# Causal attention in a fused two-layer kernel: probabilities scaled on GpSimd, another order of the units, first projections among the feed-forward products

**Trace summary.** The page is one execution under the profiler, slowest core; times in us unless marked ns, Lnnn a source line. Parts: engine busy times, 40 slices in busy tenths (PEclk is TensorE's granted clock), DMA queues, the critical chain, the costliest instruction groups (busy, mean ns, idle before and its releaser), DMA issues. The chain is left out here.

```text
span 1878.9 us, 30671 instructions
## 1 busy us (share of the span) xinstructions
PE 1802.8 (96%) x11306; PEld 1104.0 (59%) x11306; DVE 1331.6 (71%) x2282; ACT 931.9 (50%) x1915; POOL 465.8 (25%) x175
## 2 busy tenths in 40 slices
PE   7879999999999999999999999996989999999995
PEld 4535555555555555555555555554557667767765
DVE  5446666666666666666666666663799999999994
ACT  2134455545544545554454455543655665665551
POOL 2100000000000000000000000001487987978785
PEclk9979999999999999999999999998999999999997
DMA  7000000000000000000000000001000000000000
GB/s 160 0 1 1 1 1 1 1 1 1 1 1 1 1 1 1 1 1 1 1 1 1 1 1 1 1 1 46 1 1 7 1 6 7 1 7 6 7 1 12
DMA packets 30020, 13.65 MB, mean 7 GB/s; under 512 B 17050, under 2 KB 29364, under 8 KB 29876
## 3 DMA queue, kind: packets, MB, share of 16 engines
q1 hardware_dynamic: 29876, 11.70, 2.7%
HBM read 9.60 MB, written 2.10 MB: 6 GB/s over the span
## 5 line engine op out<-in xcount | busy, mean ns | idle before, releaser
L418 DVE TENSOR_REDUCE neg_max<-pair 128x1 f32<-128x256 f32 (+7 forms) x512 | 358.7, 752 | 136.5 <-PE pair L664 91.2
L311 ACT ACTIVATE slots<-flip 128x512 f32<-128x512 f32 x256 | 149.7, 598 | 441.9 <-PE flip L678 441.8
L338 ACT ACTIVATE probs<-pair,neg_max 128x128 f32<-128x128 f32 (+5 forms) x448 | 330.3, 751 | 40.6 <-PE flip L678 33.3
L658 PE MATMUL pair<-qk_sb 64*128 64x512 f32 (+3 forms) x1536 | 327.5, 531 | 5.9 <-ACT probs L338 5.0
L678 PEld LDWEIGHTS flip<-ident,probs 128*128 128x128 f32 x2048 | 223.5, 141 | 151.4 <-issue 119.8
L1034 POOL MEMSET earlier<- 128x64 f32 x1 | 0.2, 151 | 1235.7 <-POOLq L231 1235.7
L678 PE MATMUL flip<-ident,probs 128*128 128x128 f32 x2048 | 294.3, 279 | 2.5 <-ACT slots L311 1.9
L401 DVE COPY slots<-flip 128x512 f32<-128x512 f32 x256 | 169.9, 685 | 140.0 <-PE flip L678 136.3
L710 PE MATMUL accum<-slots,v_sb 128*64 128x512 f32 (+3 forms) x1024 | 234.8, 538 | 1.2 <-ACT slots L311 0.8
L658 PEld LDWEIGHTS pair<-qk_sb 64*128 64x128 f32 x1536 | 120.4, 188 | 107.6 <-issue 66.0
L1090 POOL TENSOR_TENSOR prod<-ks,qs 128x1024 f32<-128x1024 f32 (+3 forms) x32 | 180.1, 5628 | 5.5 <-DVE qs L1429 5.0
(11 more groups left out here) (173 smaller groups left out, 2756.9 us busy)
## 6 DMA issues: line engine op xcount, KB each, us to landing
x<-in_L_attn_x SPq DMA_DIRECT2D x4, 512.0 KB, 5.1
out<-x SPq DMA_DIRECT2D x8, 256.0 KB, 2.3
slow_sb<-in_L_attn_w_slow SPq DMA_DIRECT2D x3, 512.0 KB, 8.0
w_qk<-in_L_attn_qkv_w SPq DMA_DIRECT2D x2, 512.0 KB, 7.4
w_sb<-in_L_ffn_W SPq DMA_DIRECT2D x1, 1024.0 KB
w_v<-in_L_attn_qkv_w SPq DMA_DIRECT2D x1, 512.0 KB, 7.5
bv_bc<-in_L_attn_qkv_b SPq DMA_DIRECT2D x1, 512.0 KB, 7.4
outw_sb<-in_L_attn_out_w SPq DMA_DIRECT2D x1, 512.0 KB, 6.9
```

What stands on the lines that cost most here:

```text
L311: act.activation(slot_rows(step, h, f), flips[bank][:].rearrange("p (k q) -> p k q", q=P), ACT.Copy).then_inc(flip_kept[bank], 1)
L338: act.activation(dst, pair[h][:, lo:hi], ACT.Exp, bias=neg_max[:, u % 2, row, h:h + 1], accum_out=row_sum[:, u % 2, row, h:h + 1]).then_in ...
L418: dve.tensor_reduce(out=neg_max[:, u % 2, row, h:h + 1], in_=pair[h][:, lo:hi], axis=AX.X, op=ALU.max, negate=True).then_inc(max_ready, 1)
L658: last = pe.matmul(pair[h][:, a:z], lhsT=q[part, P * r:P * (r + 1)], rhs=k[part, a - lo:z - lo], start=True, stop=z < hi)
```

**Old kernel.**

| | value |
|---|---|
| median of three runs | 1880.6 us |
| profiled execution, its own time | 1880.68 us |
| its span in the profile | 1878.9 us |
| TensorE (PE) busy | 1802.8 us, 96% |
| VectorE (DVE) busy | 1331.6 us, 71% |
| ScalarE (ACT) busy | 931.9 us, 50% |
| GpSimd (POOL) busy | 465.8 us, 25% |
| mean granted TensorE clock | 0.982 |

**Task.**

```python
xn = _layernorm(x, axis=-1)
x = x + _L0_attn_ref(xn, ...) + _L0_ffn_ref(xn, ...)
xn = _layernorm(x, axis=-1)
x = x + _L1_attn_ref(xn, ...) + _L1_ffn_ref(xn, ...)

# _L0_attn_ref
qkv = jnp.einsum('bse,ehd->bshd', x, qkv_w) + qkv_b
q, k, v = jnp.split(qkv, 3, axis=-1)
logits = jnp.einsum('bqhd,bkhd->bhqk', q, k) / jnp.sqrt(q.shape[-1])
logits = jnp.where(mask, logits, _large_negative_number(logits.dtype))
probs = jax.nn.softmax(logits, axis=-1)
attn = jnp.einsum('bhqk,bkhd->bqhd', probs, v)
return jnp.einsum('bqhd,hde->bqe', attn, out_w) + out_b
```

**Modification.**

- GpSimd scales each row block of the probabilities by its reciprocal, in place, and a transposition waits for that. The reciprocals are taken per row block. The spreading, transposing and copying of the reciprocals goes, and `keep_att` on ScalarE copies `accum` in place of the multiplication on VectorE.
- The order within the unit is another one on all engines, as are the banks of the transposes.
- The projections of unit 0 and the feed-forward products share one order; the pass with u = -1 goes, and the last sequence's feed-forward branch stands behind the first scores of unit 0.

```diff
@@ -155,8 +155,13 @@
     accum_at = Tally([
             ((1,), -1), ((0,), -1),
     ])
+    scaled_at = Tally([
+            ((2, 0), -1), ((3, 1), -1), ((2, 1), -1), ((7, 1), 0), ((3, 0), -1), ((7, 0), 0), ((0, 1), 0),
+            ((6, 1), 0), ((0, 0), 0), ((1, 1), 0), ((6, 0), 0), ((1, 0), 0), ((5, 0), 0), ((5, 1), 0),
+            ((4, 1), 0), ((4, 0), 0),
+    ])
     recips_at = Tally([
-            ((0,), -1), ((1,), -1),
+            ((2,), -1), ((3,), -1), ((7,), 0), ((6,), 0), ((0,), 0), ((5,), 0), ((1,), 0), ((4,), 0),
     ])
 
     ctx = ExitStack()
...
@@ -182,9 +187,7 @@
         v_sb = sb("v_sb", [P, 2, ROWS, 4 * D])
         neg_max = sb("neg_max", [P, 2, ROWS, 2])
         row_sum = sb("row_sum", [P, 2, ROWS, 2])
-        recip = sb("recip", [P, 2, GB, 2])
-        recip_x = sb("recip_x", [P, 2, GB, 2, D])
-        recip_T = sb("recip_T", [P, 2, 512])
+        recip = sb("recip", [P, 2, ROWS, 2])
...
@@ -287,7 +290,7 @@
                     pool.tensor_tensor(rstd[:, b, :], rstd[:, b, :], minus_half[:], ALU.pow).then_inc(rstd_ready, 1)
 
                 def add_bias(b):
-                    pool.wait_ge(xn_ready, b + 1)
+                    pool.wait_ge(xn_ready, min(b + 2, B))
                     pool.tensor_tensor(x1[:, b, :, :], x1[:, b, :, :],
                                        outb_bc[:].unsqueeze(1).broadcast_to([P, ROWS, E]), ALU.add).then_inc(xob_ready, 1)
 
@@ -297,6 +300,36 @@
                     deviation(b)
                     add_bias(b - 1)
                 add_bias(B - 1)
+
+                def scale(u, row, h):
+                    if done(u):
+                        return
+                    scaled_at.meet(u, row, h)
+                    lo, hi = place_of(row)
+                    part = probs_last[:, h, :] if step_of(row) == LAST else probs[:, h, step_of(row) % 2, lo:hi]
+                    pool.wait_ge(recip_ready, recips_at(u, row))
+                    pool.tensor_scalar(part, part, recip[:, u % 2, row, h:h + 1], 0.0, ALU.mult, ALU.add).then_inc(scaled, 1)
+
+                def unit(u):
+                    scale(u - 1, 2, 0)
+                    scale(u - 1, 3, 1)
+                    scale(u - 1, 2, 1)
+                    scale(u, 7, 1)
+                    scale(u - 1, 3, 0)
+                    scale(u, 7, 0)
+                    scale(u, 0, 1)
+                    scale(u, 6, 1)
+                    scale(u, 0, 0)
+                    scale(u, 1, 1)
+                    scale(u, 6, 0)
+                    scale(u, 1, 0)
+                    scale(u, 5, 0)
+                    scale(u, 5, 1)
+                    scale(u, 4, 1)
+                    scale(u, 4, 0)
+
+                for u in range(UNITS + 1):
+                    unit(u)
 
             @block.scalar
             def _(act):
@@ -338,54 +371,74 @@
                     act.activation(dst, pair[h][:, lo:hi], ACT.Exp, bias=neg_max[:, u % 2, row, h:h + 1],
                                    accum_out=row_sum[:, u % 2, row, h:h + 1]).then_inc(probs_ready, 1)
 
-                def keep_recip(u, g):
+                def keep_att(u, g):
                     if done(u):
                         return
-                    act.wait_ge(misc_made, misc_at(u, "r", g))
+                    act.wait_ge(weighed, weighed_at(u, ("first", "high")[g]))
                     if u:
...
@@ -428,26 +481,20 @@
                                       bv_bc[:, n * 2 * D:(n + 2) * 2 * D].unsqueeze(1).broadcast_to([P, 2, 4 * D]),
                                       ALU.add).then_inc(misc_kept, 1)
 
-                def invert(u, g):
+                def invert(u, row):
                     if done(u):
                         return
-                    dve.wait_ge(probs_ready, max(exps_at(u, r, h) for r in range(GB * g, GB * (g + 1)) for h in range(2)))
-                    if u:
-                        dve.wait_ge(misc_made, misc_at(u - 1, "r", g))
-                    dve.reciprocal(recip[:, g, :, :], row_sum[:, u % 2, GB * g:GB * (g + 1), :]).then_inc(recip_step, 1)
-                    dve.wait_ge(recip_step, recips_at(u, g))
-                    dve.tensor_copy(recip_x[:, g, :, :, :], recip[:, g, :, :].unsqueeze(3).broadcast_to([P, GB, 2, D])
-                                    ).then_inc(recip_ready, 1)
-
-                def normalise(u, g):
+                    recips_at.meet(u, row)
+                    dve.wait_ge(probs_ready, max(exps_at(u, row, h) for h in range(2)))
+                    dve.reciprocal(recip[:, u % 2, row, :], row_sum[:, u % 2, row, :]).then_inc(recip_ready, 1)
+
+                def keep_att(u, g):
                     if done(u):
                         return
-                    accum_at.meet(u, g)
-                    dve.wait_ge(misc_kept, misc_at(u, "r", g))
                     dve.wait_ge(weighed, weighed_at(u, ("first", "high")[g]))
                     if u:
                         dve.wait_ge(misc_made, misc_at(u - 1, "o", g))
-                    dve.tensor_tensor(att_T[:, g, :], accum[:], recip_T[:, g, :], ALU.mult).then_inc(att_kept, 1)
+                    dve.tensor_copy(att_T[:, g, :], accum[:]).then_inc(att_kept, 1)
 
                 def add_part(u, g):
                     if done(u):
@@ -459,42 +506,48 @@
                     dve.tensor_tensor(rows, misc[:].rearrange("p (r e) -> p r e", r=GB), rows, ALU.add).then_inc(misc_kept, 1)
 
                 def unit(u):
-                    keep_flip(u - 1, 2, 1, 1, 0)
-                    invert(u - 1, 0)
-                    invert(u - 1, 1)
+                    invert(u - 1, 2)
+                    invert(u - 1, 3)
+                    keep_part(u + 1, 0, 1)
+                    maximum(u, 7, 0)
                     maximum(u, 7, 1)
-                    maximum(u, 7, 0)
+                    if u == 0:
+                        add_branch(B - 1)
+                    keep_flip(u - 1, 3, 1, 1, 0)
                     keep_flip(u - 1, 3, 0, 1, 1)
-                    keep_flip(u - 1, 2, 0, 1, 0)
+                    maximum(u, 0, 0)
+                    invert(u, 7)
                     maximum(u, 0, 1)
+                    keep_values(u + 1, 0)
+                    maximum(u, 6, 0)
                     maximum(u, 6, 1)
-                    maximum(u, 6, 0)
-                    maximum(u, 0, 0)
-                    keep_part(u + 1, 0, 0)
+                    keep_flip(u - 1, 4, 0, 0, 1)
+                    keep_flip(u - 1, 4, 1, 0, 1)
+                    invert(u, 6)
+                    invert(u, 0)
+                    keep_values(u + 1, 1)
                     keep_flip(u, 0, 0, 0, 0)
-                    keep_values(u + 1, 0)
-                    keep_flip(u - 1, 4, 0, 0, 0)
-                    keep_flip(u, 0, 0, 1, 1)
-                    normalise(u - 1, 1)
                     maximum(u, 1, 1)
+                    maximum(u, 1, 0)
                     maximum(u, 5, 1)
-                    maximum(u, 1, 0)
                     maximum(u, 5, 0)
-                    keep_values(u + 1, 1)
+                    keep_part(u + 1, 1, 1)
                     keep_flip(u, 0, 1, 1, 1)
-                    keep_part(u + 1, 1, 0)
+                    invert(u, 5)
+                    invert(u, 1)
+                    keep_flip(u, 0, 0, 1, 0)
                     maximum(u, 2, 0)
+                    maximum(u, 4, 0)
                     maximum(u, 2, 1)
                     maximum(u, 4, 1)
-                    maximum(u, 4, 0)
-                    keep_flip(u, 1, 0, 1, 0)
                     keep_flip(u, 1, 1, 1, 1)
                     add_part(u - 1, 1)
-                    normalise(u - 1, 0)
-                    keep_part(u + 1, 0, 1)
+                    invert(u, 4)
+                    keep_flip(u, 2, 0, 1, 0)
+                    add_part(u - 1, 0)
                     maximum(u, 3, 0)
+                    keep_flip(u, 2, 0, 0, 1)
                     maximum(u, 3, 1)
-                    add_part(u - 1, 0)
 
                 def statistics(b):
                     dve.wait_ge(x_loaded[b], 16)
...
+                statistics(2)
+                norm(2)
+                multiply(1, 0)
+                add_branch(0)
+                multiply(1, 1)
+                keep_xnT(2)
+                multiply(1, 2)
                 dve.wait_ge(v_loaded, 32)
                 dve.wait_ge(bq_scaled, 1)
-                dve.wait_ge(ffn_added, 2 * B)
-                for u in range(-1, UNITS + 1):
+                statistics(3)
+                norm(3)
+                multiply(2, 0)
+                keep_part(0, 0, 1)
+                add_branch(1)
+                multiply(2, 1)
+                keep_values(0, 0)
+                keep_xnT(3)
+                multiply(2, 2)
+                multiply(3, 0)
+                keep_values(0, 1)
+                keep_part(0, 1, 1)
+                add_branch(2)
+                multiply(3, 1)
+                multiply(3, 2)
+                for u in range(UNITS + 1):
                     unit(u)
 
```

(227 more changed lines are left out.)

13 lines of the change are left out of this document (6 added, 7 removed).

**Predicted.** TensorE was taken to set the pace, busy for all 36.00 us of a 36 us stretch. The sum was 1880.6 - 38.6 (transposes) - 14 (start) + 13 (new waits) = 1841 us, range 1818 to 1868 us.

**After the run.** The kernel now needs 3.1% less time.

The changed kernel takes 1819.03 us (median of four runs, 1818.50 to 1819.78) beside 1877.63 us for the kernel before (median of four, 1873.88 to 1882.52); the ratio is 0.9687, with a 95% interval of 0.9663 to 0.9710. The profiled execution took 1818.95 us, its span is 1817.2 us and its mean granted TensorE clock 0.988. The gain is 58.6 us, half as much again as the 39.6 us forecast; the forecast started from 1880.6 us, so 3.0 us of the distance between 1841 and 1819.03 us are in the kernel before.

The account below looks back on a forecast made before the run.

Parts of the forecast that it names:

- 38.6 us less for transposes no longer done: Steady attention on TensorE: removing eight reciprocal transposes per unit saves their busy time, 38.1 us for 253 of 256, so 38.6 us.
- 14 us less at the start: Start, 90 to 105 us: first unit's projections moved among feed-forward products save about 9 us, a clock staying up some 5.
- 13 us more for new waits: Each unit: flips waiting for GpSimd scaling and probability buffers freed later cost an estimated 0.4 us, 13 us over 32 units.
- 9 for the projections of the first unit: Start: six projections run one by one in 15 us; among feed-forward products they cost perhaps 5 to 6, saving about 9.
- 5 for a clock that stays up: First unit: granted clock was 0.50; some 5 us more is saved if it then stays up.

**Why the forecast was right in direction and range, and wrong in three of its steps.**

The forecast was 1841 us with a range of 1818 to 1868 us, from 38.6 us less for transposes no longer done, 14 us less at the start, and 13 us more for new waits. The direction and the bottleneck held: TensorE is busy for 36.00 us of 36 on both sides. The range held by 1 us only, at its lower end. The main causes of the 58.6 us: 25 to 28 us from the 256 transposes of reciprocals that TensorE no longer does (the kernel before without its normalisation took 1851.19 us against 1876.54 us, and 28 us less than it between executions of the same mean granted clock, 0.985), 11 to 16 us from the new order and its first unit (1835.35 us with the new order, the scaling on GpSimd and the old start; 11 us by executions at a clock of 0.986), and about 16 us from the new start (1819.03 us).

The 38.6 us for the transposes were too much. The forecast took the busy time of their rows, 38.1 us for 253, as their price. Pipelined products overlap their neighbours, and what counts is how much later the next one starts: 0.44 us for four, 28 us for all. Adding 256 transposes to the changed kernel cost 27.6 us, and taking those of the reciprocals from the kernel before shortened 31 units by 26.8 us. The Trainium skill, page Perfetto Trace Analysis, section Identifying the Most-Contended Engine, calls matmul busy time no good measure of how close a kernel is to roofline, because pipelined instructions look smaller in the trace. Here too it was no good measure, but it erred the other way: one transpose has 0.151 us of busy time and added 0.108 us to the kernel.

The 0.4 us per unit for new waits, 13 us in all, were charged for something that did not come: TensorE waited about 1.3 us from 121 to 1215 us, nearly the whole attention, 0.3 us of it for GpSimd. The charge rested on a two-operand product of 2,370 ns for 1,024 columns; scaling by one scalar per partition takes 1,125 ns. The worry itself was sound: with the scaling written as a product of two tensors, 1,894 ns, the kernel took 1834.75 us, 15.7 us more. The Trainium skill, page GPSIMD Engine Reference, section Engine selection, says that GpSimd takes about twice VectorE's time for two inputs and is near line rate for one; the two forms here, 1,894 and 1,125 ns on GpSimd, go the same way, and VectorE's time for the same scaling was not measured.

The new order had no term in the sum, and is worth 10.1 us over the 31 units: the kernel before without its normalisation, with no reciprocals and no scaling at all, still took 1100.3 us for them against 1090.2 us. A unit in the middle takes 35.87 us there and 35.65 us in the changed kernel, some 7 us in all; about 3 us are in the last two units. Both kernels have 11,050 matmul records, and in the middle the difference is not a wait of TensorE, which was busy for 999.77 of 1,000 us in the one and for 970.00 of 970 us in the other; so the order of its products is what differs. What the traces show is a price for each change between three kinds of product: full 128x128 ones (transposes, projections), scores of 64 rows and weightings of 64 columns. A group of four transposes is followed after 0.44 us by more transposes, and after 0.53 to 0.58 us by a weighting; a weighting is followed after 1.01 us by transposes and by scores alike. The old order has 24 such changes per unit, the new one 22. Exchanging three pairs of neighbours in the changed kernel, so that it had 25, cost 25.6 us, of which some 13 us are not a wait; where one exchange stands alone in the timeline it costs 0.15 us. By that number two changes are 0.30 us per unit, somewhat more than the 0.22 us that separate the two orders in the middle. That the changes are the whole of it is argued, not shown, and the 3 us in the last two units were not traced further. The Trainium skill, page TensorEngine Tiling (Array Packing), section Key Properties, says that changing the tiling mode drains TensorE; the later starts agree with that, and no row shows the drain itself.

The start was put at 14 us, 9 for the projections of the first unit and 5 for a clock that stays up, where putting the old start back cost 16.3 us. The size is nearly right and its parts are not. With the old start, seven projections (the six of the first unit and one of the second) took from 89.0 to 102.5 us; in the changed kernel, six of them among the feed-forward products and one ahead of the first scores, they start 0.86 to 1.03 us before what follows them, 6.2 us in all, so about 7 us are saved. Three waits of 1.1 us for the transposed input are gone. The last feed-forward branch, 5.5 us, now stands in the wait between the first and the second scores, which begin 8.5 us apart with it and 6.7 us apart without it, so that some 3.7 us are saved. These are differences of start times; no run parted them.

The clock's 5 us hold for some executions only. With idle time filled, so that the clock stayed at 1.00, the old start took 1835.75 us against 1835.35 us; but the fall it prevented lasted for part of one 5 us stretch. In the profiled execution of the kernel before the clock was at 0.50, the lower of its two levels (1.2 of 2.4 GHz), from about 95 to past 115 us, after TensorE had been busy for 2.45 of 5 us; that is longer than in any of the others, and its first weighting came 3.5 us later than in the kernel without the normalisation, which has the same start. Executions of the kernel before with a mean clock of 0.981 to 0.982 took 1880.52 to 1880.78 us, those with 0.985 to 0.986 on the same chip 1873.65 to 1875.69 us. The traced execution is of the first sort (1880.68 us, 0.982), the others have no trace; as far as their mean clock tells, the longer fall goes with a loss of some 6 us where it occurs. What brings it about in one execution and not in another stays open. The changed kernel, in whose trace it did not occur, repeats within 1.3 us where the kernel before spreads over 8.6 us.

Two errors nearly cancelled in the steady part: 11 to 12 us too much for the transposes against 10 us for an order that was not priced, which is luck. What moved the gain from the forecast's 39.6 us to 58.6 us is above all the 13 us of waits that did not come. The start gave 2 us more than forecast, and most of the rest is in the first unit: its last weighting came 4.4 us earlier once the normalisation was left out (3.5 us of that ahead of any product that was left out, where the clock had been low), and another 2.6 us earlier in the new order.

**What to carry to other kernels.**

Price a matmul that is to be removed by how much sooner its successor starts in the timeline, not by its busy time, which here was 40% too high. On a saturated TensorE the order of the products has a price of its own: keep products of one kind together, be it full 128x128 ones, scores of 64 rows or weightings of 64 columns. Work moved to GpSimd is safe while its chain has slack, and the form decides that: the scalar form was free where the two-tensor form, on an engine half idle, cost 15.7 us.

**What the runs showed of the hardware.**

By its spans in the profile, GpSimd scales 128 partitions by a scalar each in 376 ns for 128 columns and 1,125 ns for 1,024: 0.84 ns per further column. A product with a second tensor read at a stride of zero took 1,894 ns for 1,024, and an ordinary one of two tensors 2,370 ns. VectorE's copies of 512 columns from `flip` to `slots` did not slow down beside it: 685 ns without GpSimd, 684 ns with it.

A change on TensorE between two of the kinds full 128x128, 64 rows and 64 columns cost about 0.15 us, though no row shows it as idle time. Transposes of 128x128 in fp32 started 0.11 us apart, while each record shows 0.27 us.
